# The order and spacing of Down's loads in a transformer layer on eight cores

### Which function is being tuned?

```python
    x = fwht(x * SU_ug) / SCALE
    x_up = x @ W_up.T * (Wscale_ug[:INTER] * SCALE)
    x_gate = x @ W_gate.T * (Wscale_ug[INTER:] * SCALE)
    x = jax.nn.silu(x_gate) * x_up
    x = fwht(x * SU_dp) / SCALE
    x = x @ W_down.T * (Wscale_dp * SCALE)      # [1024, 8192] @ [8192, 2048] per core
```

### Which lines change?

Down's tiles of a unit are loaded in the order 1, 3, 0, 2. VectorE waits for tiles 1 and 3 ahead of the first sum of a unit and for tiles 0 and 2 ahead of the second. The four quarters of z of a pass are issued four products apart.

```diff
@@ down_weight_sum
             if which == 1:
-                for k in range(4):
-                    v.wait_ge(*landed9(unit_at[n] + k))
+                v.wait_ge(*landed9(unit_at[n] + 1))
+                v.wait_ge(*landed9(unit_at[n] + 3))
                 v.wait_ge(pe_prod, e + 4)
                 v.tensor_tensor(out=o[:, 0], in0=a21, in1=a22, op=ALU.add).then_inc(ve_s1, 1)
             elif which == 2:
+                v.wait_ge(*landed9(unit_at[n]))
+                v.wait_ge(*landed9(unit_at[n] + 2))
                 v.wait_ge(ve_s1, n + 1)
                 v.wait_ge(pe_prod, e + 6)
@@ gpsimd_program
-        for n in range(12, len(later)):
+        order = list(range(12, unit_at[UNITS]))
+        for du in range(DOWN_UNITS):
+            order += [unit_at[UNITS + du] + x for x in (1, 3, 0, 2)]
+        order += list(range(AT_LAST, len(later)))
+        for n in order:
@@ sync_program
         for c in range(1, 4):
-            if c >= 2:
-                y.wait_ge(pe_prod, 14 * (UNITS + 4 * (c - 1)))
             for j, (half, kh) in enumerate(QUARTERS):
+                if c >= 2 or j >= 1:
+                    y.wait_ge(pe_prod, 14 * (UNITS + 4 * (c - 1)) + 4 * j)
                 y.dma_start(out=zs3[c % 2][:, 16 * half + 8 * kh:16 * half + 8 * kh + 8, :],
```

### Where does the old version spend its time?

The page is one execution under the profiler, slowest core; times in us unless marked ns, Lnnn a source line. Parts: engine busy times, 40 slices in busy tenths (PEclk is TensorE's granted clock), DMA queues, the critical chain, the costliest instruction groups (busy, mean ns, idle before and its releaser), DMA issues.

```text
span 1796.1 us, 25638 instructions; the slowest of 8 cores (1778.2 to 1796.1 us)
## 1 busy us (share of the span) xinstructions
PE 1712.9 (95%) x8456; PEld 752.1 (42%) x8456; DVE 743.3 (41%) x1028; ACT 639.4 (36%) x1043; POOL 219.8 (12%) x326
## 2 busy tenths in 40 slices
PE   5999999999999999999999999999599989999995
PEld 2333333444444444444444444444234434444443
DVE  0134334226355343434434344343254645453374
ACT  0167777655312333333333333333143123131122
POOL 4000100009541000000000000000000000001000
PEclk9999999999999999999999999999899999999998
DMA  9625550637466566555666556554544654826515
GB/s 143 96 44 95 97 97 1 192 41 126 96 143 113 108 112 116 93 100 107 115 119 133 99 111 115 109 100 85 110 123 74 129 115 85 187 55 120 116 35 193
DMA packets 84750, 190.70 MB, mean 106 GB/s; under 512 B 11024, under 2 KB 44432, under 8 KB 82864
## 3 DMA queue, kind: packets, MB, share of 16 engines
q0 software_dynamic: 39696, 128.22, 41.6%
q1 hardware_dynamic: 44640, 57.17, 11.0%
q10 hardware_dynamic: 288, 3.67, 1.0%
HBM read 280.94 MB, written 29.36 MB: 173 GB/s over the span
## 4 chain that ended last, share of the span: by engine, by line
PE 86%; DMA 7%; issue 2%; ACT 2%; DVE 1%; POOL 1%; SPq 0%; ACTq 0%; DVEq 0%; POOLq 0%
PE ps L624 51%; PE ps L450 11%; PE ps L807 6%; DMA wgroup<-wd 3%; PE ps L615 2%; PE ps L599 2%; PE ps L463 2%; PE ps L479 2%; DMA wkv<-wkv 2%; PE ps L692 2%; PE ps L482 2%; PE ps L584 2%; DMA zscratch<-zt 1%; PE ps L506 1%; PE ps L498 1%
## 5 line engine op out<-in xcount | busy, mean ns | idle before, releaser
L624 PE MATMUL ps<-tsum,wsum 128*128 128x512 bf16 x1392 | 305.2, 379 | 0.0
L624 PE MATMUL ps<-xm,wgroup 128*128 128x512 bf16 x928 | 209.8, 379 | 0.0
L624 PEld LDWEIGHTS ps<-tsum,wsum 128*128 128x128 bf16 x1392 | 136.2, 98 | 164.2
L861 ACT ACTIVATE e<-ps 128x1024 bf16<-128x1024 f32 x192 | 148.4, 808 | 62.4 <-PE ps L463 62.4
L624 PEld LDWEIGHTS ps<-xm,wgroup 128*128 128x128 bf16 x928 | 90.8, 98 | 109.3
L1135 DVE SCALAR_TENSOR_TENSOR hact<-ps,fmisc,silu 128x512 bf16<-128x512 f32 x70 | 52.5, 750 | 183.8 <-ACT silu L922 183.1
L450 PE MATMUL ps<-xbuf,wq 128*128 128x512 bf16 x512 | 126.5, 381 | 0.0
L1182 DVE TENSOR_TENSOR p<-ps,p 128x512 f32<-128x512 f32 x58 | 40.0, 692 | 195.6 <-PE ps L624 195.6
L450 PE MATMUL ps<-att,wo 128*128 128x512 bf16 x512 | 117.6, 379 | 0.0
L913 ACT CAST zt<-ps 128x512 bf16<-128x512 f32 x128 | 74.7, 583 | 112.5 <-PE ps L584 92.7
L1411 POOL DMA_DIRECT2D wgroup<-wu x64 | 34.3, 538 | 593.4 <-PE ps L624 576.3
(11 more groups left out here) (157 smaller groups left out, 2233.4 us busy)
## 6 DMA issues: line engine op xcount, KB each, us to landing
wgroup<-wu POOLq DMA_DIRECT2D x64, 512.0 KB, 8.4
wgroup<-wg POOLq DMA_DIRECT2D x64, 512.0 KB, 12.6
wgroup<-wd POOLq DMA_DIRECT2D x56, 512.0 KB, 10.3
zscratch<-zt SPq DMA_DIRECT2D x128, 128.0 KB, 6.8
zset<-zscratch SPq DMA_DIRECT2D x12, 1024.0 KB, 16.2
wq<-wq POOLq DMA_DIRECT2D x16, 512.0 KB, 7.0
wo<-wo POOLq DMA_DIRECT2D x16, 512.0 KB, 9.6
r<-x SPq DMA_DIRECT2D x8, 1024.0 KB, 11.1
```

The costliest lines, as they stand in the source:

```text
L624: mm = t.matmul(out, weights[:, k, :], moving[:, k, :], start=(first and k == 0), stop=(k == 7), skip_group_check=True)
L861: s.activation(out=e3[n % NE][:, :, c0:512], in_=pS[:, n % 2, :, c0:512], func=AF.Exp, scale=0.125).then_inc(sc_e, 1)
```

### What were the times without the change?

| What | Value |
| --- | --- |
| Time, median of 3 runs | 1799.16 us (1798.64 to 1891.73) |
| The profiled execution, time | 1797.67 us |
| The profiled execution, span of the slowest core (core 3) | 1796.1 us |
| Spans of cores 0 to 7 | 1794.0, 1779.9, 1783.3, 1796.1, 1794.9, 1780.4, 1778.2, 1794.1 us |
| TensorE matmul busy, core 3 | 1712.9 us (95%) |
| VectorE busy, core 3 | 743.3 us (41%) |
| TensorE waiting for the gather of L1249, 1380 to 1660 us, cores 0, 1, 3, 4, 7 | 7.4, 1.1, 8.8, 7.4, 7.7 us |
| TensorE waiting for L1309 at the start of Down's last stage, core 3 | 4.1 us |
| DMA share from 1420 to 1440 and from 1440 to 1460 us, core 3 | 0.99 and 0.92 |
| Load of one weight tile of Down, 512 KB, issue to landing, median | 10.3 us |

### What did the forecast say?

TensorE was taken to bound the kernel in Down; removing 8.75 us of stops and 3.9 us of slow products, together 12.6 us, took 1799.16 to 1786.6, forecast as 1787 us with a little for contention, range 1783 to 1796.

### Faster or slower?

Change in run time: -1.0%.

The changed kernel takes 1781.78 us (median of five runs, 1780.57 to 1783.34) where the kernel before took 1800.76 us beside it: a ratio of 0.9899, 95% interval 0.9888 to 0.9909, so 1.0% faster. The profiled execution took 1780.57 us; its spans are 1765.6 to 1779.0 us, cores 0 and 4 the slowest; core 4 is shown.

The account below looks back on a forecast made before the run.

Parts of the forecast that it names:

- Where TensorE stops, and what a stop costs: In Down, at 1448.48 and 1558.44: stops of 5.12 and 3.63 us plus 3.9 us of slow products, together 12.6 us.
- VectorE's wait for the tiles as the cause of TensorE's stops: In Down, VectorE's 9.11 and 7.62 us waits for the last of four tiles cause TensorE's stops; both go.
- Those ahead of Down ... stay.: Waits ahead of Down, like the first stages and the last stage's 4.1 us starting wait, stay unchanged.
- The change moves both sides.: In Down, three quarters of z leave about 7 us later each; the first sum's two tiles start about 3.5 us earlier.
- The feared shift of the stop by one unit: Late z quarters delay the next unit's loads and sum; the stop only moves one unit, at about 1800 us.

### Why the prediction missed: one stop more than it counted, and another part of the change behind it

Main cause: the order in which the four weight tiles are issued. With nothing but the new order in the kernel before it took 1782.34 us, a ratio of 0.9903, where the whole change gave 0.9899. The queue that issues the loads works in order; in the old order its first load waited for the slot that comes free third, so four loads left within 2.3 us, just when z's 4 MB left as well. In the new order three tiles are under way before z enters, on DMA engines that had been idle (share 0.03 from 1405 to 1410 us, core 4).

- *Where TensorE stops, and what a stop costs.* The prediction summed two stops (5.12 and 3.63 us) and the slow products behind them (3.9 us) to 12.6 us. From the first mixing product of Down to its last stage the changed kernel took 13.3 us less. This held.
- *VectorE's wait for the tiles as the cause of TensorE's stops.* It held, and it is a threshold: in this schedule TensorE tolerates 4.0 us of it (waits of 9.11 and 7.62 us gave stops of 5.12 and 3.63). With the order alone VectorE still waited 2.06 and 2.71 us on the slowest core and TensorE didn't stop, so a partial cure of the wait was a full cure of the stop.
- *"Those ahead of Down ... stay."* The prediction left TensorE's waits ahead of Down as they were. This step failed, and it is why the time came out 5 us below the forecast, just under the low end of the range (1783). The tiles of Down's first unit are awaited not in Down but in VectorE's program for the last unit of the stage before, which makes their sums at its start and holds up all that follows. Issued by the new order, the first of them leaves two products sooner (1251.79 against 1254.94 us on core 3), VectorE's wait for them fell from 14.29 us (core 3) to 10.54 us (core 4), and TensorE's stop from 6.43 to 2.67 us. With these four tiles alone put back in the old order the kernel took 1788.46 us, 6.7 us more and 1.5 us from the forecast. The table of TensorE's waits for the whole span had this stop, and the text of the earlier stage shows that it sums the weights of one unit ahead; the prediction looked only where the edited function acts, and the edited queue feeds the other too. The wait for the scatters of z just before Down fell as well, on the four slower cores from 11.1 to 11.6 us down to 9.3 to 10.8 us; it stayed short with the first unit in the old order (8.3 to 9.6 us on its four slower cores), so it may hang on the tiles of the second unit, which now leave earlier; no run separated that.
- *"The change moves both sides."* The forecast gave the spaced loads of z a full part of the cure. Alone they brought the kernel to 1796.19 us, a ratio of 0.9976. Of each two neighbouring cores (0 and 1, 2 and 3, 4 and 5, 6 and 7) one runs ahead; there the last tile for the second unit of pass 1 landed 16.4 to 18.6 us after issue, where it had taken 19.7 to 21.3, and TensorE's stops went. On the other core, which sets the time, it took 21.5 to 23.7 us where it had taken 22.0 to 23.8, and stops of 3.3 to 6.5 us were left. The reasoning that z is what the tiles contend with was right: with z issued 8 to 14 products later and nothing else changed, the last tile landed after 10.2 to 14.0 us, the stops in Down went, and the time was 1789.74 us. What failed was the size: beside the tiles the first two quarters take 9.2 to 13.1 us each, longer than the 6.9 us between two, so spacing by four products never empties z's queue while the tiles are under way. The Trainium skill's page "DMA: Bandwidth & Descriptors", section "Queues, rings and completion order", has each DMA engine take turns between the queues that have work, packet by packet. If that were all, only whether the other queue is empty would count, not how much waits in it. The trace agrees on the cores behind (23.8 us on the slowest with four quarters sent at once, 23.7 us with them spaced), but not on those ahead, which gained some 3 us although z's queue was never empty there either. What else delays the core behind, its neighbour's loads perhaps, no run separated.
- *The feared shift of the stop by one unit.* It didn't come: no core of the changed kernel shows VectorE waiting for a tile in Down's units.
- *The awaits in twos.* Nothing: with all four awaited at once again the changed kernel took 1783.14 us, a ratio of 0.9905, inside its interval (0.9888 to 0.9909).

### What carries over to other kernels?

A queue that issues loads in order should be given them in the order in which their buffers come free, or the slowest release ahead holds back all behind it; here 3.5 us at the front of the queue took 5 to 7 us off VectorE's wait for the last tile (9.11 to 2.06 and 7.62 to 2.71 us), as they put three tiles ahead of the competing transfer. When a queue is edited, list everything that consumes from it, in every stage, and look at each one's wait before summing a gain. Before counting on spacing out a competing transfer, compare the time that a piece takes under contention (here 9.2 to 13.1 us) with the gap (6.9 us), and judge the effect on every core: four of eight lost their stops, and the four that set the time kept a part of theirs.

### What did the runs show of the hardware?

A tile took 6.1 to 6.8 us from one landing to the next while z was in flight (kernel before, core 3: 1424.5, 1430.6, 1437.3 and 1444.1 us, issue plus landing time) and 2.5 to 3.4 us with z issued late (core 0: 1428.4, 1431.8, 1434.9 and 1437.4 us). Neighbouring cores did not fare alike: in the kernel before the last of the four took 19.7 to 21.3 us from issue to landing on cores 1, 2, 5 and 6, and 22.0 to 23.8 us on cores 0, 3, 4 and 7.

A short stop of TensorE can cost more than its length. In the changed kernel core 3 stopped for 1.81 us ahead of L584 and its next 16 matmuls took 3.61 us at a granted clock of 1.00, the 2.4 GHz level; core 4 stopped for 2.67 us at the same place and the same 16 matmuls took 5.30 us at a mean granted clock of 0.66 over the 5 us, so mostly at the 1.2 GHz level:

```profile
1276.50:1280.10 3.60, 3.60 (x17) 1.70 (x18) 1.69 (x3) 1.24 (x2) 0.53 (x1) 1.00 0.06 20
```

```profile
1278.00:1283.00 5.00, 5.00 (x17) 1.89 (x15) 1.36 (x3) 1.24 (x2) 0.53 (x1) 0.66 0.28 41
```

These are rows of busy time by stretch, core 3 and then core 4: the stretch, its length, busy us and instructions of TensorE, its weight loads, VectorE, ScalarE and GpSimd, the clock granted to TensorE as a share of the full one, the DMA share and GB/s. The length of the stop doesn't tell the two cases apart: with four tiles awaited at once core 5 stopped for 2.66 us at this place and went on at 1.00 (16 matmuls in 3.61 us), and with the new order alone core 3 stopped for 2.22 us and went on at 0.69 over the next 5 us (5.12 us). What decides it, no run here shows.
